# Gathering the first source rows from x, in fourteen slots

**Trace summary.** How to read it: one execution, slowest core, us unless ns; L and a number is a source line. 1 busy time by engine, 2 the same in 40 slices (tenths; PEclk the granted TensorE clock), 3 DMA queues, 4 the chain that set the end, 5 groups by cost and what they waited for, 6 DMA issues and landing times.

```text
span 2135.0 us, 42596 instructions
## 1 busy us (share of the span) xinstructions
PE 1523.1 (71%) x11663; PEld 1298.8 (61%) x11663; DVE 1665.8 (78%) x5512; ACT 1357.0 (64%) x3959; POOL 1503.9 (70%) x1572
## 2 busy tenths in 40 slices
PE   6688888888887888887874433677767777777750
PEld 5466666666766666666674333666656767777640
DVE  5777888788898888888865553799997777887787
ACT  3777887777877777888654533687874444343514
POOL 0777777777777777777777777777777777777700
PEclk9899999999999999999865555599999889999985
DMA  6576766676443333334464444778876777878742
GB/s 187 159 177 152 178 167 171 153 172 161 109 110 101 105 106 101 99 98 113 125 169 115 111 116 119 195 222 228 226 222 192 216 218 211 233 230 226 223 128 61
DMA packets 336879, 342.00 MB, mean 160 GB/s; under 512 B 67138, under 2 KB 266684, under 8 KB 336634
## 3 DMA queue, kind: packets, MB, share of 16 engines
q1 hardware_dynamic: 279998, 231.80, 41.9%
q0 software_dynamic: 50176, 104.07, 16.3%
q10 hardware_dynamic: 6460, 3.34, 0.6%
HBM read 246.09 MB, written 90.16 MB: 157 GB/s over the span
## 4 chain that ended last, share of the span: by engine, by line
POOL 39%; DVE 27%; issue 16%; DVEq 6%; DMA 4%; PE 2%; ACT 1%; SPq 1%; POOLq 0%; ACTq 0%
POOL gtab L921 28%; POOL ra L1048 11%; DVEq L739 5%; DVE ring L1159 4%; DVE ring L1169 3%; DVE ring L1174 2%; DVE bank L1183 2%; DMA ring<-btab 2%; DVE ring L1164 2%; DVE ring L1180 2%; DVE ring L1161 2%; DMA gtab<-ring,idx 1%; DVE ra L1144 1%; PE bank L1634 1%; DVE bank L1150 1%
## 5 line engine op out<-in xcount | busy, mean ns | idle before, releaser
L1048 POOL DMA_INDIRECT ra<-ptab,gis x784 | 749.4, 956 | 287.2 <-issue 234.6
L921 POOL DMA_INDIRECT gtab<-ring,idx x784 | 754.3, 962 | 238.8 <-issue 234.0
L937 ACT ACTIVATE rt<-rt 128x256 f32<-128x256 f32 x536 | 216.4, 405 | 294.2 <-DVE rt L977 294.2
L998 PE MATMUL bank<-ring 128*128 128x78 f32 x1568 | 269.6, 329 | 126.2 <-DMA ring<-in_edge_attr 74.2
L998 PEld LDWEIGHTS bank<-ring 128*128 128x128 f32 x1568 | 247.8, 240 | 136.5 <-issue 107.3
L1634 PE MATMUL bank<-ring 128*128 128x130 f32 x1312 | 197.2, 306 | 70.5 <-DVE ra L1541 48.7
L1259 PE MATMUL bank<-ring 128*128 128x78 f32 x1568 | 208.1, 277 | 45.5 <-DVE ring L1151 40.7
L1259 PEld LDWEIGHTS bank<-ring 128*128 128x128 f32 x1568 | 196.1, 195 | 58.6 <-DVE ra L1144 56.3
L1634 PEld LDWEIGHTS bank<-ring 128*128 128x128 f32 x1312 | 178.0, 214 | 79.5 <-DVE ra L1541 53.0
L1286 PEld LDWEIGHTS bank<-wm,ring 128*128 128x128 f32 x1568 | 214.8, 199 | 6.0
L1286 PE MATMUL bank<-wm,ring 128*128 128x128 f32 x1568 | 216.0, 283 | 0.0
(11 more groups left out here) (284 smaller groups left out, 3629.3 us busy)
## 6 DMA issues: line engine op xcount, KB each, us to landing
ring<-in_edge_attr SPq DMA_DIRECT2D x196, 256.0 KB, 3.5
ring<-gtab SPq DMA_DIRECT2D x89, 393.0 KB
gtab<-ring SPq DMA_DIRECT2D x36, 687.8 KB
ra<-in_edge_weight SPq DMA_DIRECT2D x132, 128.0 KB
ring<-gtab SPq DMA_DIRECT2D x49, 327.5 KB
ring<-reld SPq DMA_DIRECT2D x196, 78.0 KB
ring<-gtab SPq DMA_DIRECT2D x49, 262.0 KB
ra<-ptab,gis POOLq DMA_INDIRECT x784
```

What stands on the lines that cost most here:

```text
L921: G.indirect_dma_start(out=gtab[group_of(i)][:, :], out_offset=bass.IndirectOffsetOnAxis(ap=idx[:, n, i:i + 1], axis=0), in_=row[i % NE][: ...
L937: k = S.activation(prl[i % NPR][:, n, :], prl[i % NPR][:, n, :], ACT.Identity, accum_out=lgs[i % 2][:, n:n + 1])
L998: k = T.matmul(bk[:, 256:256 + W], row[i % NE][:, n, 0:H], od2[i % NO2][:, n, :], start=(first and n == 0), stop=(n == 3), skip_group_chec ...
L1048: G.indirect_dma_start(out=gp[i % NGP][:, n, :], out_offset=None, in_=ptab[:, :], in_offset=bass.IndirectOffsetOnAxis(ap=gis[:, n, i:i + 1 ...
```

**Timings so far.**

| what | us |
|---|---|
| time, median of 3 (lowest, highest) | 2136.29 (2132.99, 2136.37) |
| the profiled execution's own time, and its span | 2136.79, 2135.0 |
| PE busy | 1523.1 (71%) |
| DVE busy | 1665.8 (78%) |
| ACT busy | 1357.0 (64%) |
| POOL busy | 1503.9 (70%) |
| L1048 POOL, the gathers: 784, mean 956 ns | 749.4 |
| L921 POOL, the scatters: 784, mean 962 ns | 754.3 |
| L1144 DVE x196, idle before it; of that "issue" | 125.5; 118.7 |
| the first use of a small load that was issued at the start (L403 DVE) | at 4.33 |
| last scatter's landing on the chain of waits (start, length) | at 2029.26, 2.39 |

**Task.**

```python
row, col = (edge_index[0], edge_index[1])          # src, dst
edge_features = jnp.concatenate([x[row], x[col], radial], axis=-1)
h = silu(edge_features @ Wm1 + bm1)
h = silu(h @ Wm2 + bm2)
messages = h @ Wm3 + bm3
out = jax.ops.segment_sum(messages, col, num_segments=x.shape[0])
```

**Modification.** The first NIX = 16 chunks' source indices are loaded straight at the start, cast, transposed and cast to integers. With them GpSimd gathers, in the prologue, rows of x for the first NX = 8 chunks, before P exists. For those chunks TensorE transposes the rows, ScalarE copies them back, and TensorE multiplies them with Wm1[0:128]. The gathers use 14 slots (the six and the eight row tiles) for the first 168 chunks, and six afterwards; the first row tile of the second layer is loaded when `h1p` is 168. VectorE reads four window offsets at a time.

```diff
+NX, NIX, ROWSLOTS = 8, 16, (5, 6, 7, 4, 3, 2, 1, 0)
+NSLOT = NGP + len(ROWSLOTS)
+ROUNDS = 12
+NWV = 4
+def slot_of(m):
+    return m % NSLOT if m < ROUNDS * NSLOT else (m - ROUNDS * NSLOT) % NGP
+def before(m):
+    return max([k for k in range(m) if slot_of(k) == slot_of(m)], default=None)
...
         def prologue_sp(e):
+            SP.dma_start(srci, A["src"][0:NIX * ME].rearrange("(m e) -> m e", e=ME)).then_inc(s["gi"], 16)
...
+        def gather(i, table):
+            b, sem = slots[slot_of(i)]
+            for n in range(4):
+                G.indirect_dma_start(
+                    out=b[:, n, :], out_offset=None, in_=table,
+                    in_offset=bass.IndirectOffsetOnAxis(ap=gis[:, n, i:i + 1], axis=0)).then_inc(sem, 16)
...
         def prologue_pool(e):
-            pass
+            e.wait_ge(s["gi"], 19)
+            for i in range(NX):
+                if i == NGP:
+                    e.wait_ge(s["c1"], 5)
+                gather(i, A["x"][:, :])
...
         def prologue_dve(e):
+            e.wait_ge(s["gi"], 16)
+            V.tensor_copy(srcf, srci).then_inc(s["gi"], 1)
             e.wait_ge(s["cst"], 16)
...
+            e.wait_ge(s["gi"], 18)
+            V.tensor_copy(gis[:, :, 0:NIX], banks[1][:, 0:4 * NIX].rearrange("p (n m) -> p n m", n=4)).then_inc(s["gi"], 1)
...
         def prologue_pe(e):
+            e.wait_ge(s["gi"], 17)
+            for n in range(4):
+                i = T.transpose(banks[1][:, n * NIX:(n + 1) * NIX], srcf[:, n * P:(n + 1) * P], ident[0:NIX, 0:NIX])
+            i.then_inc(s["gi"], 1)
...
+        def windows(eng, m, n):
+            _, v = nc.values_load_multi_w_load_instructions(
+                baser[0:1, m:m + n], engines=[eng], min_val=0, max_val=TOP,
+                skip_runtime_bounds_check_because="the prologue takes the minimum with TOP, and no node is below zero")
+            return v
...
         def row_load(e, i):
             e0 = edge0(i)
+            e.wait_ge(s["h1p"], ROUNDS * NSLOT)
...
         def layer_pool(e):
             e.wait_ge(s["tp"], 13 * 16)
             e.wait_ge(s["r2"], 3)
-            e.wait_ge(s["b3"], 48)
-            e.wait_ge(s["rb"], 1)
-            e.wait_ge(s["c1"], 5)
-            e.wait_ge(s["r3"], 5)
             for t in TICKS:
                 i = chunk(t, 0)
-                if i is not None:
-                    e.wait_ge(s["h1p"], i + 1 - NGP)
-                    for n in range(4):
-                        G.indirect_dma_start(
-                            out=gp[i % NGP][:, n, :], out_offset=None, in_=ptab[:, :],
-                            in_offset=bass.IndirectOffsetOnAxis(ap=gis[:, n, i:i + 1], axis=0)).then_inc(s[f"gp{i % NGP}"], 16)
+                if i is not None and i >= NX:
+                    if i == NGP + 3:
+                        e.wait_ge(s["flag"], 1)
+                    if i == NGP + 6:
+                        e.wait_ge(s["tq"], 13 * 16)
+                    if before(i) is not None:
+                        e.wait_ge(s["h1p"], before(i) + 1)
+                    gather(i, ptab[:, :])
...
         def layer_act(e):
+                i = chunk(t, 2)
+                if i is not None and i < NX:
+                    e.wait_ge(s["xt"], 13 + i + 1)
+                    S.copy(slots[slot_of(i)][0], banks[4][:, :].rearrange("p (n e) -> p n e", n=4)).then_inc(s["xtc"], 1)
...
         def layer_dve(e):
-                rows_read(e, t - R0)
+                rows_window(wine, t - R0)
                 i = chunk(t, 8)
+                if i is not None and i % NWV == 0:
+                    winh = windows(mybir.EngineType.DVE, i, NWV)
+                rows_read(e, t - R0, wine)
...
-                    v = acch[:, bass.ds(window(V, i), W)]
+                    v = acch[:, bass.ds(winh[i % NWV], W)]
...
         def layer_pe(e):
+                i = chunk(t, 2)
+                if i is not None and i < NX:
+                    gathered(e, i)
+                    e.wait_ge(s["xtc"], 13 + i)
+                    for n in range(4):
+                        k = T.transpose(banks[4][:, n * P:(n + 1) * P], slots[slot_of(i)][0][:, n, :], ident)
+                    k.then_inc(s["xt"], 1)
                 i = chunk(t, 3)
...
+                    if i < NX:
+                        e.wait_ge(s["xtc"], 13 + i + 1)
+                        T.matmul(bk[:, :].rearrange("p (n e) -> p n e", n=4), wm1a[:, 0, :], v, start=False, stop=True,
+                                 skip_group_check=True).then_inc(s["h1p"], 1)
```

More of the change, by code:

```diff
@@ L33, in edge0, with times @@
     return min(m * ME, LASTB)
+def slot_of(m):
+    return m % NSLOT if m < ROUNDS * NSLOT else (m - ROUNDS * NSLOT) % NGP
+def before(m):
+    return max([k for k in range(m) if slot_of(k) == slot_of(m)], default=None)
+def times(m):
+    return sum(1 for k in range(m + 1) if slot_of(k) == slot_of(m))
 def group_of(m):
@@ L133 @@
 USED = {"z0": 2, "zx": 1, "z1": 1, "brow": 48, "cst": 16, "risrc": 48, "ridst": 48, "ld": 224, "c0": 1, "c1": 5,
-        "b3": 48, "r0": 12, "rt": 8, "r1": 8, "r2": 12, "xt": 13, "xtc": 13, "r3": 8, "bsr": 1, "relrow": 3, "rd": 64, "rb": 1,
+        "b3": 48, "gi": 19, "r0": 12, "rt": 8, "r1": 8, "r2": 12, "xt": 13 + NX, "xtc": 13 + NX, "r3": 8, "bsr": 1, "relrow": 3, "rd": 64, "rb": 1,
         "rel": 2, "flag": 1, "c2": 5, "wt": 2, "c3": 1, "wready": 1, "pp": 13, "pv": 13, "qp": 13, "qv": 13, "tp": 208, "tq": 208,
@@ L168, in take @@
         return v
-PRO = ("z0", "zx", "z1", "brow", "cst", "risrc", "ridst", "ld", "c0", "c1", "b3", "r0", "rt", "r1", "r2", "xt", "xtc",
+PRO = ("z0", "zx", "z1", "brow", "cst", "gi", "risrc", "ridst", "ld", "c0", "c1", "b3", "r0", "rt", "r1", "r2", "xt", "xtc",
        "r3", "bsr", "relrow", "rd", "rb", "rel", "flag", "c2", "wt", "c3", "wready", "pp", "pv", "qp", "qv", "tp", "tq",
@@ L283, in gnn_kernel @@
         bm3r = take(ra, [H])
-        ra.off = NB * (H + 2) + FREE
-        brow, bres, bpart = take(ra, [3, H])[0:1], take(ra, [2, 3 * H])[0:1], take(ra, [3, 3 * H], bf16)[0:1]
+        assert ra.off <= NB * (H + 2) + FREE
+        ra.off = NB * (H + 2) + FREE + NGP * 4 * H
+        relrow, qrow = [take(ra, [2, ME], bf16) for _ in range(2)]
+        bpart = take(ra, [3, 3 * H], bf16)[0:1]
         mn, mx, bs = take(ra, [2]), take(ra, [2]), take(ra, [2])
@@ L289, in gnn_kernel @@
         ones1 = take(ra, [1])
-        assert ra.off <= NB * (H + 2) + FREE + NGP * 4 * H
-        ra.off = NB * (H + 2) + FREE + NGP * 4 * H
-        relrow, qrow = [take(ra, [2, ME], bf16) for _ in range(2)]
         stp, stq = [[take(ring, [4, H]) for _ in range(13)] for _ in range(2)]
@@ L296, in gnn_kernel @@
         sp1 = take(ring, [1])
+        brow, bres = take(ring, [3, H])[0:1], take(ring, [2, 3 * H])[0:1]
+        srci, srcf = take(ring, [ME], i32)[0:NIX], take(ring, [ME])[0:NIX]
         ring.off = 0
@@ L384, in prologue_act, with gathered @@
                 S.copy(stq[q][:, 0:nq, :].rearrange("p i f -> p (i f)"), banks[1 + q % 4][:, 0:nq * P]).then_inc(s["qv"], 1)
-        def prologue_pool(e):
-            pass
+        def gather(i, table):
[4 more added lines that the diff above has]
+                    in_offset=bass.IndirectOffsetOnAxis(ap=gis[:, n, i:i + 1], axis=0)).then_inc(sem, 16)
+        def gathered(e, i):
+            e.wait_ge(slots[slot_of(i)][1], 64 * times(i))
+        def prologue_pool(e):
+            e.wait_ge(s["gi"], 19)
[3 more added lines that the diff above has]
+                gather(i, A["x"][:, :])
         def prologue_dve(e):
@@ L430, in prologue_dve @@
             e.wait_ge(s["r2"], 1)
-            V.tensor_copy(gis[:, :, :], mds0).then_inc(s["r2"], 1)
+            V.tensor_copy(gis[:, :, NIX:M], mds0[:, :, NIX:M]).then_inc(s["r2"], 1)
             e.wait_ge(s["r2"], 3)
@@ L486, in prologue_pe @@
             e.wait_ge(s["cst"], 16)
+            e.wait_ge(s["gi"], 17)
+            for n in range(4):
+                i = T.transpose(banks[1][:, n * NIX:(n + 1) * NIX], srcf[:, n * P:(n + 1) * P], ident[0:NIX, 0:NIX])
+            i.then_inc(s["gi"], 1)
             for t in range(14):
+                if t == 3:
+                    e.wait_ge(s["gi"], 19)
                 if t in (3, 6):
@@ L704, in gnn_kernel @@
         lgs = [take(ring, [4]) for _ in range(2)]
+        slots = [(gp[j], s[f"gp{j}"]) for j in range(NGP)] + [(row[j][:, :, 0:H], s[f"sc{j}"]) for j in ROWSLOTS]
         TICKS = range(-6, LASTT)
@@ L880, in row_load @@
             e0 = edge0(i)
+            e.wait_ge(s["h1p"], ROUNDS * NSLOT)
             if i >= NE:
-                e.wait_ge(s[f"sc{i % NE}"], 64 * (i // NE))
+                e.wait_ge(s[f"sc{i % NE}"], 64 * (i // NE + ROUNDS))
                 e.wait_ge(s["rp"], i - NE + 1)
@@ L906, in slots_done @@
                 if i >= j:
-                    e.wait_ge(s[f"sc{j}"], 64 * ((i - j) // NE + 1))
+                    e.wait_ge(s[f"sc{j}"], 64 * ((i - j) // NE + 1 + ROUNDS))
         def rows_sp(e, r):
```

(34 more changed lines are left out.)

**Outcome.** The edit saved 1.7% of the run time.

The changed kernel takes 2097.45 us (median of 8 runs, 2095.65 to 2099.3), the kernel before 2134.96 us (8 runs, 2132.41 to 2136.37). The ratio is 0.9826, with a 95% interval of 0.9816 to 0.9837: 37.5 us less.

The account below looks back on a forecast made before the run. GpSimd was taken to bound the kernel from first gather to last scatter. From 2136 us, an earlier start took 39 off and later P and slot waits gave 7 back: 2104 us, range 2095 to 2120.

Parts of the forecast that it names:

- GpSimd bounds the kernel from end to end: First gather to last scatter: 1568 indirect DMAs at 1.26 us take 1973 us; a tail of about 105 us stays.
- Start at 7 to 10 us: GpSimd's first gather in the prologue, after a small load, two casts and four transposes, was put at 7 to 10 us.
- 37 to 40 us from the earlier start: Gathering from x before P is stored takes 37 to 40 us out of GpSimd's 46.8 us wait.
- Take off 5 to 8 us: Loss in the prologue: extra 2 MB of gathers delay P and first tick; chunk 14 waits for chunk 0's slot.
- the sum: Forecast time of the whole kernel: 2136 - 39 + 7, or 2104 us.
- the base: Time of the kernel before, from which the forecast subtracts, taken as 2136 us.
- A pace of 4.8 us a chunk is in reach, with little to spare: Engines behind GpSimd catch up from 80 us, so chunk 168 is through TensorE near 888 us.
- VectorE's terms: VectorE's time per chunk: 4.2 to 4.3 us busy plus 0.6 for the window's load, perhaps 0.45 saved.
- The strongest counter-case: Waits between engines hold the pipeline at 5.03 us a chunk, GpSimd loses its lead: 2141 us; chance of slower 0.03.

**Why the prediction was right.**

The main cause: GpSimd's 1568 indirect DMAs follow one another almost without a gap from the first gather to the last scatter, about 1.26 us each, and the change starts this row 41.9 us earlier (first gather at 5.4 us instead of 47.3). It keeps 36.6 us of that over the wait for P, the last scatter comes 37.8 us earlier, and the measured time fell by 37.5 us, from 2134.96 to 2097.45 us. Gathers from x are the start: without them, with all the rest in place, the kernel took 2132.8 us. The 14 slots hold the lead: with six slots and six chunks gathered from x it took 2137.1 us, since GpSimd stood still for 45.5 us. Without either of these two no gain clear of the noise was left. The grouped loads (VectorE reads four window offsets at a time) let the other engines catch up: without them the changed kernel took 2116.4 us, about half of the gain, and added alone to the kernel before they gave 2135.4 us, nothing.

Point by point:

- That GpSimd bounds the kernel from end to end, at 1.26 us an indirect DMA, was right. Its busy time is the same before and after (1503.9 and 1504.1 us), and the tail behind the last scatter is 105.7 and 106.8 us. The Trainium skill, "Perfetto Trace Analysis", section "DMA Instruction — SWDGE (GPSIMD)", says that such an instruction's span ends when the last descriptor is written and not when the data has moved. The traces agree: the last scatter of the kernel before is busy for 0.96 us and its data lands 2.39 us after its start. So it is the issuing, not the moving, that fills GpSimd's time here.
- "Start at 7 to 10 us" was mis-sized: it was 5.4 us. The prediction's 37 to 40 us from the earlier start measured 41.9 us.
- "Take off 5 to 8 us" for a later P and for the slot that chunk 14 needs was right as a range, with 5.3 us for P and 0.25 us for the slot, 5.6 us in all; the sum took 7 us. The slot costs so little because P holds GpSimd up before: it gets to chunk 14 only at 83 us, when TensorE has just freed the slot, and not at 78 us. Two waits in a row on one engine overlap; the later one takes only what the earlier one left.
- Of the 6.5 us between the forecast of 2104 us and the measured time, the start makes 2.9 us (41.9 for 39), the amount taken off 1.4 us (5.6 for 7), and the base 1.0 us (2136 in the sum, 2135.0 measured in eight runs). The remaining 1.2 us are less than the 3.7 us by which the eight runs of the changed kernel differ.
- "A pace of 4.8 us a chunk is in reach, with little to spare" was right as to the condition: chunk 168 had to be through TensorE near 888 us. It was through at 865.6 us, on average 4.66 us a chunk from chunk 0 at 82.9 us, and 4.35 us between 100 and 400 us, while catching up. VectorE's terms (4.2 to 4.3 us busy, 0.6 us for the window's load, 0.45 us of it saved) add up to 4.35 to 4.45 us. That this sum was met is partly luck, as two of its terms were off. Between 100 and 400 us VectorE was busy 3.85 us a chunk (265.7 us in 69 chunks), and its idle time before the window addition fell from 58.0 us in 61 chunks to 13.5 us in 69, from 0.95 to 0.20 us a chunk; other idle time makes the rest. So the saving was mis-sized, 0.75 us and not 0.45, and the busy time, taken from stretches behind 400 us, was too high.
- The strongest counter-case, a pipeline held at 5.03 us a chunk all the way and 2141 us, did not come in any run. The nearest is the changed kernel with window offsets loaded one by one: 5.0 us a chunk between 100 and 400 us, but 4.6 us between 600 and 800 us. So it gave back only part of the lead and took 2116.4 us.

What stays open: how the gathers from x make P 3.8 us later. The delay is there when the loads of x have been issued: ScalarE's queue was done with them at 24.7 to 25.7 us in the three kernels with gathers from x, and at 21.9 to 22.4 us in the three without. The extra traffic fits (the DMA engines' busy share in the first 60 us rises from 0.72 to 0.79), but no run isolated it. The other 1.6 us by which P is late come without gathers from x, and no run shows their cause.

**What to carry to other kernels.**

When one engine issues back to back from its first to its last instruction, its first start is worth its full length: look at what it waits for at the start, and give it work that needs only inputs. Such a lead must have a place to be kept, here buffers that lie unused until later, and the engines behind must be faster than the leader until the buffers shrink again. The early start without the buffers gained nothing here, the buffers without the early start nothing clear of the noise, and the faster VectorE alone nothing. So a saving on an engine off the critical path, which shows nothing by itself, can be worth 19 us once another change has made it the one that must catch up.

**What was not expected of the hardware.**

How long the load of one register holds VectorE differs from stretch to stretch, and the median over the whole span hides it. The lines are for the kernel before in the whole span, between 100 and 400 us, and between 600 and 800 us (count; ns min/median/max, first to last):

```profile
L739 DVEq TENSOR_LOAD <-baser x392: 299/306/6527, 94.8 to 2011.9; - x196
...
L739 DVEq TENSOR_LOAD <-baser x61: 299/530/6527, 99.3 to 396.3; - x61
...
L739 DVEq TENSOR_LOAD <-baser x40: 299/302/311, 605.3 to 797.3; - x40
```

Behind each stand another 183 and 23 ns of register work. Between 100 and 400 us the mean of such a load is 0.91 us, three times the whole span's median. In the changed kernel one load brings four windows' offsets and takes hardly longer:

```profile
L786 DVEq TENSOR_LOAD <-baser x17: 337/1146/2683, 115.0 to 392.8; - x17
```

Its mean is 0.98 us, 0.24 us a chunk. That is 0.67 us a chunk less, most of the 0.75 us by which VectorE's idle time before the window addition fell. The long loads come where the DMA engines are busy (share 0.70 between 100 and 400 us, 0.39 between 600 and 800 us); that the traffic makes them long is not shown. The Trainium skill, "DMA: Bandwidth & Descriptors", section "Latency and other measured facts", gives a floor of about 600 ns for such a load and says that the compiler unrolls it four times to spread it. The 302 ns between 600 and 800 us lie below that floor, and the trace decides. That it pays to read four at a time, the trace bears out where VectorE is what must catch up.

The spread between runs of one kernel is as large as what small changes of GpSimd's mean cost would make. In the profiled execution of the kernel before, GpSimd was busy 1503.7 us in its indirect DMAs (means of 956 and 962 ns) and the span was 2135.0 us; with the grouped loads added to that kernel, and nothing else, it was 746.7 + 751.9 = 1498.6 us (952 and 959 ns) and 2130.6 us, though the medians of the two kernels' times are 0.4 us apart. Three or four nanoseconds in each of 1568 instructions are 5 us, so single spans are not to be compared below that.
